# Last batch of a fused attention and feed-forward kernel: steps 14 and 15 interleaved with two late feed-forward tiles, tail reordered

## The edit

Step 14's transposed scores are issued among the scores of step 15, so that DVE's row maxima of step 15 run while ACT does the exponentials of step 14. Tiles 2 and 3 of batch 2's feed-forward (indices 0 and 1 of `LATE`) take the form that the four tiles of batch 3 have: rounded values scaled back in fp32, transposed, split in high and low parts, and one split product of 12 matmuls that DVE adds once. The scaling back moves from ACT (four calls a tile) to POOL (one). The rows of step 15's stacks are sent by two queues, SP's and ACT's. All products of groups 0 and 1 with the output weight move from step 15's scores into its second half, each after what it shares a bank with. The orders on PE, ACT, DVE and POOL in the tail are new. The removed lines of the old orders stand in the kernel above; the diff is cut to the new ones and what they touch.

```diff
+LATE = (2, 3, 0, 1, 2, 3)
...
+        late_step = [mag[:], xh[:, 3, :], mag[:], xh[:, 3, :], half_of(tmp, 1), half_of(rot, 1)]
+        late_deq = [xh[:, 0, :], xh[:, 1, :], half_of(qk, 0), half_of(qk, 1), xh[:, 0, :], xh[:, 1, :]]
+        late_bank = [slot[0], slot[1]] + slot
+
...
                         q.dma_start(xh[:], w_out.rearrange("(g p) n -> p g n", p=P)).then_inc(s_wout_ld, 16)
+                    if last and hg == 2:
+                        stack_rows(q, s + 1, 3, ((0, 0), (1, 0)), qkT_hi, s_qk_hi)
+                        stack_rows(q, s + 1, 3, ((2, 0),), qkT_lo, s_qk_lo)
+                    elif not (last and hg == 3):
                         stack(s + 1, (hg + 1) % G)
                     if first and hg == 3:
                         q.wait_ge(s_wq_T, 3)
...
                         if not first:
+                            store(b - 1, range(2) if last else range(TT))
+                        if last:
+                            for w in range(2):
+                                q.wait_ge(s_fin, w + 1)
+                                q.dma_start(out_t[b - 1, LATE[w]], x1[:, LATE[w], :]).then_inc(s_out, 16)
+                        if not first:
                             q.wait_ge(s_out, 16 * TT * b)
...
 
             def last_out(t, groups):
 
+                if groups[0] == 0 and t < 2:
+                    pe.wait_ge(s_fin, t + 1)
+                elif groups[0] == 0 and t == 2:
+                    banks_free(G * B - 1)
...
+            def late_transpose(w):
+                pe.wait_ge(s_z[w], 12)
+                if w >= 2:
+                    pe.wait_ge(s_x1, TT * (B - 1) + LATE[w] + 1)
                 for g in range(G):
+                    mm = pe.transpose(block_of(late_bank[w], g), block_of(late_deq[w], g), ident[:])
                 mm.then_inc(s_xT, 1)
 
+            def late_ffn(w):
+                t = LATE[w]
+                pe.wait_ge(s_xlo, w + 1)
+                split_product(late_bank[w][:], lambda g: hT_hi[:, t, g, :], lambda g: hT_lo[:, t, g, :],
...
+            def late_steps(s):
+
+                for u in range(3):
+                    scores(s, 2, u)
+                transpose_qk(s + 1)
+                for u in range(3, 6):
+                    scores(s, 2, u)
+                attend(s - 1, 1, range(4, 8), 8, False, False)
+                for u in range(6, 9):
+                    scores(s, 2, u)
+                late_transpose(0)
+                scores(s, 2, 9)
+                attend(s - 1, 1, range(8, 10), 10, False, True)
+                scores(s, 2, 10)
+                transpose_max(s, 2)
+                late_ffn(0)
+                pe.wait_ge(s_mneg, s + 1)
+                scores(s + 1, 3, 0)
+                t_scores(s, 2, 0, True)
+                scores(s + 1, 3, 1)
+                t_scores(s, 2, 1, True)
+                t_scores(s, 2, 2, True)
+                for v in range(3, 6):
+                    scores(s + 1, 3, v - 1)
+                    t_scores(s, 2, v, True)
+                attend(s, 2, range(0, 4), 4, True, False)
+                for v in range(6, NST):
+                    t_scores(s, 2, v, True)
+                    scores(s + 1, 3, v - 1)
+                late_transpose(1)
+                scores(s + 1, 3, 9)
+                attend(s, 2, range(4, 8), 8, False, False)
+                scores(s + 1, 3, 10)
+                attend(s, 2, range(8, 10), 10, False, True)
+                transpose_max(s + 1, 3)
+                late_ffn(1)
+
...
+            def last_step(s):
 
                 last_scores(s, 0)
+                last_out(0, (0, 1))
                 last_scores(s, 1)
+                last_attend(s, 0)
+                last_scores(s, 2)
                 last_out(0, (2,))
                 last_scores(s, 3)
+                last_attend(s, 1)
                 last_scores(s, 4)
                 last_out(0, (3,))
                 last_scores(s, 5)
                 last_scores(s, 6)
+                last_out(1, (0, 1))
+                last_scores(s, 7)
                 last_attend(s, 2)
+                last_scores(s, 8)
+                last_out(1, (2,))
+                last_scores(s, 9)
                 last_out(1, (3,))
+                last_out(2, (0, 1))
                 last_attend(s, 3)
+                last_out(2, (2, 3))
+                last_out(3, (0, 1, 2))
+                late_transpose(2)
                 last_out(3, (3,))
+                late_ffn(2)
+                for w in range(3, len(LATE)):
+                    late_transpose(w)
+                    late_ffn(w)
 
...
+            def late_scaled(w):
+                act.wait_ge(s_z[w], 3)
                 for g in range(G):
...
+            def late_steps(s):
+
+                ffn_ln_apply(B - 2, 2)
+                ffn_ln_apply(B - 2, 3)
+                late_scaled(0)
+                qk_hi(s + 1)
+                stack_rows(act, s + 1, 3, ((2, 1), (0, 1)), qkT_hi, s_qk_hi)
+                late_x_hi(0)
+                stack_rows(act, s + 1, 3, ((1, 1),), qkT_lo, s_qk_lo)
+                shift_row(s, 2)
+                late_scaled(1)
+                att_hi(s - 1, 1)
+                for v in range(8):
+                    exp(s, v)
+                late_x_hi(1)
+                exp(s, 8)
+                exp(s, 9)
+                shift_row(s + 1, 3)
 
...
+            def late_round(w):
+                pool.wait_ge(s_z[w], 9)
+                pool.tensor_tensor(late_val[w], late_val[w], late_step[w], ALU.add).then_inc(s_z[w], 1)
+                pool.wait_ge(s_z[w], 10)
+                pool.tensor_tensor(late_val[w], late_val[w], late_step[w], ALU.subtract).then_inc(s_z[w], 1)
+                pool.wait_ge(s_z[w], 11)
+                pool.tensor_tensor(late_deq[w].rearrange("p (g n) -> p g n", g=G),
+                                   late_val[w].rearrange("p (g n) -> p g n", g=G),
+                                   late_scale(w).unsqueeze(2).to_broadcast([P, G, P]), ALU.mult).then_inc(s_z[w], 1)
+
+            late_round(0)
...
+
+            row_max(s - 1, 2, 0)
+            dve.wait_ge(s_rope, s + 1)
+            late_block_scales(0)
+            row_max(s - 1, 2, 1)
+            row_max(s - 1, 2, 2)
+            late_steps(0)
+            row_max(s - 1, 2, 3)
+            qk_lo(s)
+            for u in range(4, NS):
+                row_max(s - 1, 2, u)
+            late_x_lo(0)
+            late_block_scales(1)
+            for k in range(4):
+                normalise(s - 2, k)
+            for u in range(3):
+                row_max(s, 3, u)
+            late_steps(1)
+            row_max(s, 3, 3)
+            row_max(s, 3, 4)
+            late_sum(0)
+            for u in range(5, 9):
+                row_max(s, 3, u)
+            late_x_lo(1)
+            row_max(s, 3, 9)
+            row_max(s, 3, 10)
+            for k in range(4):
+                normalise(s - 1, k)
+            late_sum(1)
 
             last_normalise(0)
             last_att_lo(0)
             last_normalise(1)
+            last_att_lo(1)
             last_moments(0)
             last_shift(0)
             last_normalise(2)
+            late_block_scales(2)
             last_moments(1)
+            late_steps(2)
+            last_shift(1)
             last_att_lo(2)
             last_normalise(3)
+            late_block_scales(3)
             last_moments(2)
+            late_steps(3)
             last_att_lo(3)
             last_shift(2)
+            late_x_lo(2)
+            late_block_scales(4)
             last_moments(3)
+            late_steps(4)
             last_shift(3)
+            late_x_lo(3)
+            late_block_scales(5)
+            late_steps(5)
+            late_sum(2)
+            late_x_lo(4)
+            late_x_lo(5)
+            late_sum(3)
+            late_sum(4)
+            late_sum(5)
 
 
         @block.gpsimd
```

More of the change, by code:

```diff
@@ L239, in build_program @@
         s_lnm = sem("last_ln_shift")
[L240 to L245, removed]
+        s_z = [sem(f"late_quant_step{w}") for w in range(len(LATE))]
+        s_xT = sem("late_x_transposed")
+        s_xhi = sem("late_xT_hi_ready")
+        s_xlo = sem("late_xT_lo_ready")
+        s_lff = sem("late_ffn_done")
+        s_fin = sem("late_tile_done")
         s_acc = sem("acc_step")
@@ L269, in half_of, with late_scale, late_rscale, late_amax @@
             return buf[:, 2 * h:2 * h + 2, :].rearrange("p t n -> p (t n)")
[L271 to L285, removed]
+        late_val = [y[:], xh[:, 2, :], y[:], xh[:, 2, :], half_of(tmp, 0), half_of(rot, 0)]
+        late_step = [mag[:], xh[:, 3, :], mag[:], xh[:, 3, :], half_of(tmp, 1), half_of(rot, 1)]
+        late_deq = [xh[:, 0, :], xh[:, 1, :], half_of(qk, 0), half_of(qk, 1), xh[:, 0, :], xh[:, 1, :]]
+        late_bank = [slot[0], slot[1]] + slot
+        def late_scale(w):
+            return scl[:, LATE[w], :]
+        def late_rscale(w):
+            return ss[:, G * (len(LATE) + w % 2):G * (len(LATE) + w % 2 + 1)]
+        def late_amax(w):
```

(147 more changed lines are left out.)

37 lines of the change are left out of this document (removed).

## The computation

```python
# x: (4, 512, 512)
h = layernorm(x)
q, k, v = split(h @ w_qkv)                      # 16 heads of 32
q, k = rope(rmsnorm(q, q_gamma)), rope(rmsnorm(k, k_gamma))
p = softmax(where(causal, q @ k.T / sqrt(32), -1e30))
x = x + (p @ v) @ w_out
h = layernorm(x)
s = max(abs(h), per block of 128) / 448         # the weight in the same way
x = x + (fp8(h / s) * s) @ (fp8(w / s_w) * s_w).T
```

## The kernel as it stood

| what | value |
|---|---|
| time, 3 runs | median 544.04 us (541.47 to 547.4) |
| the profiled execution, its own time | 542.48 us |
| its span in the trace | 540.7 us |
| mean granted clock of PE in it | 0.962 |
| busy share PE / DVE / ACT / POOL | 86% / 73% / 41% / 50% |
| chain that ended last, by engine | PE 64%, DVE 25%, ACT 5%, issue 2%, DMA 2% |
| the load of x1, 1024 KB, issue to landing | 5.5 us |
| a store of an output tile, 256 KB | 2.2 us |

### Profiler output for the unedited kernel

The page is one execution under the profiler, slowest core; times in us unless marked ns, Lnnn a source line. Parts: engine busy times, 40 slices in busy tenths (PEclk is TensorE's granted clock), DMA queues, the critical chain, the costliest instruction groups (busy, mean ns, idle before and its releaser), DMA issues.

```text
span 540.7 us, 8972 instructions
## 1 busy us (share of the span) xinstructions
PE 466.9 (86%) x3202; PEld 344.1 (64%) x3202; DVE 392.6 (73%) x1026; ACT 224.0 (41%) x484; POOL 271.8 (50%) x189
## 2 busy tenths in 40 slices
PE   0983879999998999998989998999999886989355
PEld 0983657768585867575767867575857652558244
DVE  4899887678685766878794769788746887675642
ACT  2720354644623445443435253535342351504441
POOL 4185193645728282766728372948364493001340
PEclk9997789999999999999999999999999996999779
DMA  8407313341462131304460312224430313320001
GB/s 241 159 8 189 90 28 82 116 103 45 95 209 60 44 75 25 94 11 104 165 173 21 80 38 65 54 56 122 134 84 0 89 30 86 110 79 2 1 19 58
DMA packets 31900, 43.88 MB, mean 81 GB/s; under 512 B 7408, under 2 KB 12400, under 8 KB 31856
## 3 DMA queue, kind: packets, MB, share of 16 engines
q1 hardware_dynamic: 27584, 38.46, 26.9%
q10 hardware_dynamic: 4272, 4.85, 3.0%
HBM read 13.80 MB, written 4.19 MB: 33 GB/s over the span
## 4 chain that ended last, share of the span: by engine, by line
PE 64%; DVE 25%; ACT 5%; issue 2%; DMA 2%; SPq 0%; POOL 0%; ACTq 0%; DVEq 0%
DVE sp L1027 7%; PE sp L481 6%; PE gp L453 6%; PE pv L525 6%; PE gp L454 6%; PE gp L455 5%; PE dn L525 5%; PE tp L505 5%; PE tp L500 3%; PE tp L466 2%; ACT prob L792 2%; DVE qkT_lo L1016 2%; PE gp L396 2%; PE sp L396 2%; PE gp L397 1%
## 5 line engine op out<-in xcount | busy, mean ns | idle before, releaser
L1027 DVE CUSTOM_DVE_ANT_0 sp<-sp,mask_q 128x128 f32<-128x128 f32 (+3 forms) x256 | 121.4, 511 | 46.2 <-PE sp L481 44.2
L792 ACT ACTIVATE prob<-tp 128x512 f32<-128x512 f32 x150 | 82.0, 602 | 71.6 <-PE tp L505 68.8
L481 PE MATMUL sp<-k_stack,q_stack 96*128 96x128 f32 (+3 forms) x256 | 77.8, 362 | 20.4 <-DVE rowmax L1027 13.6
L453 PE MATMUL gp<-wqkv_hi,hT_hi 128*128 128x384 f32 x256 | 91.5, 357 | 2.3 <-ACT v L773 2.3
L454 PE MATMUL gp<-wqkv_lo,hT_hi 128*128 128x384 f32 x256 | 87.6, 342 | 0.0
L1324 POOL TENSOR_TENSOR ss<-ss,half_neg 128x32 f32<-128x32 f32 x16 | 87.0, 5440 | 0.2
L455 PE MATMUL gp<-wqkv_hi,hT_lo 128*128 128x384 f32 x256 | 87.1, 340 | 0.0
L1334 POOL TENSOR_TENSOR rot<-qk,rope_c 128x512 f32<-128x512 f32 x32 | 40.8, 1297 | 75.9 <-ACT qk L772 74.6
L772 ACT COPY qk<-gp 128x256 f32<-128x256 f32 x64 | 23.9, 374 | 109.9 <-PE gp L455 96.3
L481 PEld LDWEIGHTS sp<-k_stack,q_stack 96*128 96x128 f32 x256 | 45.3, 198 | 36.6 <-DVE rowmax L1027 27.5
L505 PE MATMUL tp<-q_stack,k_stack 97*128 97x384 f32 (+2 forms) x240 | 67.1, 361 | 0.0
(11 more groups left out here) (216 smaller groups left out, 854.5 us busy)
## 6 DMA issues: line engine op xcount, KB each, us to landing
q_stack<-qkT_hi SPq DMA_DIRECT2D x128, 64.0 KB, 2.0
k_stack<-qkT_hi SPq DMA_DIRECT2D x120, 64.0 KB, 2.0
q_stack<-qkT_lo SPq DMA_DIRECT2D x64, 64.0 KB, 2.0
x<-in_L_attn_x SPq DMA_DIRECT2D x4, 1024.0 KB, 5.5
out<-x SPq DMA_DIRECT2D x16, 256.0 KB, 2.2
k_stack<-qkT_lo SPq DMA_DIRECT2D x60, 64.0 KB, 2.0
xh<-in_L_attn_x ACTq DMA_DIRECT2D x3, 1024.0 KB, 6.5
prob<-in_L_attn_w_qkv SPq DMA_DIRECT2D x3, 384.0 KB, 6.0
```

Of the source, the lines that this page charges most:

```text
L453: pe.matmul(dst, a_hi[:, i, :], w_hi[:, i], start=(i == 0), stop=False)
L481: mm = pe.matmul(bank[:, lo:lo + width], q_st[:, j, t * P:(t + 1) * P], k_st[:, j, 0:width], start=(i == 0), stop=True, skip_group_check=True)
L792: act.activation(prob[:, v, :], tp[v % 2][:], ACT.Exp, scale=SM_SCALE).then_inc(s_exp, 1)
L1027: ins = dve.tensor_tensor_reduce(out=src, in0=src, in1=mask_q[:, N - w:N], scale=1.0, scalar=NEG, op0=ALU.add, op1=ALU.max, accum_out=m[:, ...
```

## A guess before measuring

The prediction took neither PE nor DVE to be full in steps 14 and 15, and DVE's order to delay the tail. Its terms, -6.5 + 1 - 5 - 1.5, gave about -12 us, so 532 us, range 525 to 540.

## Timing with the edit

Change in run time: -2.9%.

The changed kernel takes 528.64 us (median of 4 runs, 527.8 to 529.4) against 544.75 us before (541.47 to 547.4). The ratio is 0.9709 with a 95% interval of 0.9667 to 0.9751, so it is faster by 16 us, 14 to 18 by the interval. The profiled execution took 529.4 us, with a span of 527.6 us, which is 13.1 us under the span profiled before.

The account below looks back on a forecast made before the run.

Parts of the forecast that it names:

- the interleave: Steps 14 and 15: row maxima of step 15 run under step 14's exponentials and products, 44.3 us to about 38, -6.5 us.
- the denser second half of step 15: Step 15, ahead of its last attend: nine more output matmuls, some 2 us of work, priced at +1 us.
- an earlier first feed-forward product: Tail, from the last attend to the first feed-forward product: 12.3 us falls to about 7, some -5 us.
- the products behind it: Tail, first to last feed-forward product, 16.7 us: transpose and product stay serial, a gain of 1 to 2 us, counted -1.5.
- the merged half: Step 14's second half run among step 15's scores: would take 16 us.
- the first half: Step 14's first half, at the start of the 44.3 us stretch: left at some 12.5 us.
- The shift row: Between step 14's two halves: adds 5 us, hidden in part by a late product.
- the last product and shift row: End of the stretch before step 15's second half: last maxima, product and shift row add 4 us.
- only the slow-clock first one may gain: Last feed-forward products in the tail: just the first, run at a slow clock, may shorten, by 1 to 2 us.
- The other side: Strongest counter-case: half clock on products between 443 and 480 us, ACT's transfers and x1's load cancel the gain, near 547 us.

## Afterwards

### Why the prediction was right, and where its terms were off

The prediction was 532 us, 525 to 540, as a sum of four terms: -6.5 for the interleave, +1 for the denser second half of step 15, -5 for an earlier first feed-forward product, -1.5 for the products behind it. The kernel took 528.64 us against 544.75.

**Main cause.** Most of the gain comes from two orderings. With steps 14 and 15 pulled apart and all else kept, the kernel took 536.55 us (ratio to the kernel before 0.9851 in place of 0.9709), a loss of 7.7 us. With DVE's and ACT's old order in the tail and all else kept it took 534.29 us (ratio 0.9833), a loss of 6.7 us. Together that is 14.4 of the 15.8 us that the ratio 0.9709 stands for; each of the two is uncertain by 3 to 4 us, and both edits together were not run. What was run is the pair with DVE's old order alone: that order cost 11.8 us by itself, 5 us of it because it does not fit ACT's new order, and with the steps apart as well the kernel took 546.92 us, slower than before by 3 us. The loss of the pair, 19.1 us, is close to the sum of 7.7 and 11.8, so the two orderings act one behind the other.

**The interleave, forecast -6.5, was mis-sized.** The mechanism was right: the row maxima of step 15 run under the exponentials of step 14. Step 14's first score to step 15's second half went from 44.0 to 34.1 us, so -9.9. The prediction gave the merged half 16 us; it took 12.0 (463 to 475 us). There PE was busy 11.88 of 12 us at the full granted clock, beside 9.66 us of DVE. The prediction found neither engine full here, but from a row for 440 to 460 us alone; from 460 to 480 us PE was busy 18.57 of 20 us at the full clock. Part of that work was late products, which now stand ahead of the merged half and behind it. In the other direction, the first half took 15.1 us and not 12.5, as it now holds two attends of step 13. The shift row took about 4 us and not 5, the last product and shift row 3 and not 4. Of the 9.9 us the interleave itself is 8.0, by the trace of the kernel with the steps apart. The first half, which the edit leaves alone, took 14.0 to 15.2 us in the traces of the seven kernels that share it, so this 8.0 is uncertain by about 1 us. In the kernel with the steps apart DVE idled for 8.0 us at one stretch and the granted clock was 0.63 over the 4 us of the second late product. The other 1.9 us belong to the late tiles' form, the earlier attends and the 24 output products that left the stretch. Their shares were not measured.

**The second half of step 15, forecast +1, came out at -0.8.** It holds nine more output matmuls ahead of the last attend, and PE had room for them. Before, PE was busy 16.09 of 18.56 us there, with nearly all the idle time in the last 5.4 us, among it a wait of 1.34 us for a low part on DVE and one of 1.13 us for an exponential on ACT. Now it is busy all of its 17.79 us. So PE was not full, as the prediction supposed, and the error is in the price: the nine matmuls filled idle time and cost nothing. Fifteen more stand behind that attend, where DVE is the one with work to do. With those fifteen put ahead of it, the attend ended 6.4 us later in the trace, and the time was 531.49 us. That is 3.5 us more by the medians, with overlapping intervals; the span was 4.1 us longer.

**The earlier first product, forecast -5, measured -4.2.** The size was near: from the last attend to that product it went from 12.3 to 8.1 us. The prediction named DVE's order alone as the cause, and it was one part of it. Lines of the kernel before, of POOL, ACT and DVE in turn:

```profile
504.76 1.27 POOL L1418 TENSOR_TENSOR y<-y,mag 128x512 f32<-128x512 f32 x1
```
```profile
511.56 1.26 ACT L848 ACTIVATE qk<-y,scl 128x128 f32<-128x128 f32 x4
...
516.02 0.56 ACT L852 CAST hT_hi<-gp 128x512 fp32r<-128x512 f32 x1
```
```profile
516.95 0.68 DVE L1280 TENSOR_TENSOR hT_lo<-gp,hT_hi 128x512 fp32r<-128x512 f32 x1
```

POOL had rounded the first tile by 506.03 us, but ACT scaled it back only from 511.56 and took its high part only at 516.02, each behind work for later tiles, and the low part on DVE cannot start before the high part is there. With the old orders of both engines put back in the changed kernel the stretch was 14.3 us, though POOL had done with the first tile 8.4 us ahead of the product. The Trainium skill's page "TensorE: Matmul & The Clock Gate", section "Architectural detail: the array is 16× 32×32, not 1× 128×128", says that "ACT/DVE are strict FIFO". The trace of that kernel agrees: on ACT the copy of the first tile's high part, whose transposes ended at 502.2 us, waited until 508.05 us behind a scaling that was not ready. The rest of the change in the tail did not shorten this stretch (14.3 us with the old orders, against 12.3 in the kernel before). The move of the scaling to POOL is part of that rest: with the scaling back on ACT and the new orders the kernel took 526.65 us, ratio 0.969, no different from 0.9709.

**The products behind it, forecast -1.5, went to +0.8 in the trace: the term with the wrong sign.** The prediction said that "only the slow-clock first one may gain". It did: the granted clock between 500 and 510 us was 0.83, and the first product began at the half clock and ended at the full one. It took 3.8 us and not 4.8. But the third product lost more than that. Stretches of the changed kernel around it (columns as above):

```profile
514.00:515.90 1.90, 0.97 (x4) 0.84 (x5) 0.87 (x2) 0.00 (x0) 1.82 (x2) 0.98 0.36 138
515.90:519.40 3.50, 3.50 (x10) 2.61 (x10) 0.00 (x0) 0.00 (x0) 1.52 (x2) 0.52 0.00 0
519.40:524.40 5.00, 3.60 (x17) 2.50 (x15) 1.89 (x3) 0.59 (x1) 0.00 (x0) 1.00 0.28 105
```

PE had idled for 1.9 us ahead of this product, and then ran nearly all of it at a clock of 0.52, its matmuls 0.43 us apart and not 0.23. It took 4.6 us, the one behind it 3.1. The Trainium skill's page "TensorE: Matmul & The Clock Gate", section "What's actually happening", has two states of PE's clock, 1.2 and 2.4 GHz, and the spacing agrees. In the traces of the six other kernels that were run the third product kept the full clock each time, behind 1.4 to 1.6 us of idle time. With the scaling on ACT, the steps apart or the output products ahead of the last attend, the stretch took 15.4, 16.3 and 16.5 us, against 16.7 in the kernel before. So the forecast of a small gain was right in kind, and the loss belongs to this one execution as far as the traces show. The other three executions of the changed kernel have a mean granted clock of 0.971 in place of 0.968.

**The other side, near 547 us, did not come.** It supposed the half clock for the dense stretch and a late load of x1. The clock was 0.83 from 440 to 460 us, where it had been 0.74, and 1.00 from 460 to 500 us. The load was close but held nothing up in this trace; in the kernel with DVE's old order DVE waited 0.60 us for it. ACT's twelve transfers did not show either: the first of step 14's transposed scores began at 462.84 us, right behind a late product and a unit of scores, and PE did not idle from 460 to 463 us.

### What to carry to other kernels

Where one half of a step is bound by one engine (row maxima on DVE) and the other by another (exponentials on ACT), run the second half of a step beside the first half of the next, also at the end of the kernel, where no other filler is left; here it was worth 7.7 us of 544. In a pipelined tail, issue the first tile's last small operations ahead of later tiles' early ones on every engine in turn. Change such orders on all engines together: one old order among new ones cost 11.8 us, where the old orders of both engines cost 6.7.

### What the hardware showed beside

Some small DVE operations in the tail took several times their usual length while POOL ran a 128x512 add or multiply. From DVE's timeline of the changed kernel and then POOL's:

```profile
501.95 1.25 DVE L1320 SCALAR_TENSOR_TENSOR f_nm<-f_mv,f_rs 128x1 f32<-128x1 f32 x1
...
508.53 0.16 DVE L1320 SCALAR_TENSOR_TENSOR f_nm<-f_mv,f_rs 128x1 f32<-128x1 f32 x1
```
```profile
501.92 1.27 POOL L1509 TENSOR_TENSOR xh<-xh 128x512 f32<-128x512 f32 x1
```

The same one-column operation takes 1.25 us when it begins 0.03 us behind a POOL instruction; it ends at 503.20, POOL's at 503.19. It takes 0.16 us at 508.53, where POOL's next add begins 0.01 us behind it. The time stands in the profile as busy time of DVE and not as a wait. A reduction of one SBUF operand, and operations with one operand in PSUM, kept their length next to POOL's work (the 0.69 us reduction, the 0.69 us low part). The Trainium skill's page "SBUF — State Buffer", section "🔬 SBUF: two separate sides", says that a DVE operation in a two-port mode, or one with two SBUF inputs beside a GpSimd one that reads SBUF, and the GpSimd operation take a shared pair of ports as an exclusive lock, whichever starts first. The ends that fall together agree with it. No run here took the overlap away, so what it costs the kernel is not known.
